# First tile: later splits of gate/up weights and later normalisation of the next x; last tile: the last down product and a transposition of heads behind the last scores

## What was changed

In the first tile the splits of the four last 512-column blocks of weights (blocks 4 to 7) move from behind chunks 2, 4, 6 and 8 to behind chunks 5, 7, 9 and 11 of VectorE's loop, and `normalise` for the next x moves from behind chunk 7 to behind chunk 15, the last. In the last tile `down` of group 6 and `transpose_heads(1)` move from group 6, ahead of the scores of group 7, to behind the loop of groups, after `weigh_values(6)` and ahead of `weigh_values(7)`.

```diff
@@ TensorE's program
-                    if grp < 6 or last and grp == 6:
+                    if grp < 6:
                         down(next(late))
...
-                    if grp == 6:
+                    if grp == 6 and not last:
                         transpose_heads(1)
                 if not last:
                     pe.wait_ge(S[1].free, pr.released(S[1]))
                     gate_up(0)
+                else:
+                    down(next(late))
+                    transpose_heads(1)
                 weigh_values(7)
@@ VectorE's program
-                    if t == 0 and k in (2, 4, 6, 8):
-                        split_gu(k // 2 + 3)
-                    if t == 0 and k == 7:
+                    if t == 0 and k in (5, 7, 9, 11):
+                        split_gu(k // 2 + 2)
+                    if t == 0 and k == CHUNKS - 1:
                         normalise()
```

## What the kernel has to compute

```python
x  = L0_attn_x                        # 16 x 256 x 128, float32
xn = layernorm(x)                     # over 128 columns, eps 1e-5
# attention: 16 heads of 8, causal, bucketed relative-position bias
sim  = q @ k.T + bias * SCALE + causal
attn = softmax(sim) @ v
a    = attn @ Wo.T + bo
# mixture of 8 experts, the 4 largest logits kept
logits  = xn @ router_weight.T + router_bias
combine = softmax over the top 4, 0 elsewhere
gate, up = split(xn @ gate_up_proj + gate_up_proj_bias)     # 256 each
act = (clip(up, -7, 7) + 1) * min(gate, 7) * sigmoid(1.702 * min(gate, 7))
f   = sum over experts of combine * (act @ down_proj + down_proj_bias)
return x + a + f
```

## The kernel as it stood

| what | value |
|---|---|
| median of 3 runs | 578.77 us (578.34 to 579.52) |
| profiled execution | 580.64 us, its span 578.8 us |
| TensorE busy | 538.7 us, 93% |
| VectorE busy | 484.8 us, 84% |
| ScalarE busy | 454.0 us, 78% |
| GpSimd busy | 225.2 us, 39% |
| granted TensorE clock, mean | 0.987 |

### Profiler output for the unedited kernel

The page is one execution under the profiler, slowest core; times in us unless marked ns, Lnnn a source line. Parts: engine busy times, 40 slices in busy tenths (PEclk is TensorE's granted clock), DMA queues, the critical chain, the costliest instruction groups (busy, mean ns, idle before and its releaser), DMA issues.

```text
span 578.8 us, 9893 instructions
## 1 busy us (share of the span) xinstructions
PE 538.7 (93%) x3594; PEld 332.5 (57%) x3594; DVE 484.8 (84%) x922; ACT 454.0 (78%) x724; POOL 225.2 (39%) x189
## 2 busy tenths in 40 slices
PE   4879999999999999999999999989999999999985
PEld 3645556655565655755566555656557565665542
DVE  4799797998879897997979989799888989699871
ACT  2775788887887878878888878879788788897771
POOL 6684432543235331544226432354224532154200
PEclk9998999999999999999999999999999999999995
DMA  6860007100061003500072000720025000620000
GB/s 187 292 239 18 4 1 255 57 1 3 33 233 46 3 2 133 178 1 3 2 236 75 1 3 2 255 56 2 2 62 221 12 2 2 194 100 1 4 1 19
DMA packets 27377, 42.56 MB, mean 74 GB/s; under 512 B 2504, under 2 KB 17920, under 8 KB 25152
## 3 DMA queue, kind: packets, MB, share of 16 engines
q1 hardware_dynamic: 27040, 41.77, 21.9%
q10 hardware_dynamic: 288, 0.16, 0.1%
HBM read 26.82 MB, written 2.25 MB: 50 GB/s over the span
## 4 chain that ended last, share of the span: by engine, by line
PE 60%; DVE 17%; ACT 15%; issue 6%; DMA 1%; SPq 1%; POOL 0%; ACTq 0%; DVEq 0%; POOLq 0%
PE y L428 15%; PE gate_up L370 8%; PE gate_up L372 7%; PE gate_up L371 7%; ACT probs L686 6%; PE values_misc L474 5%; DVE row_max L901 5%; DVE u_buf L891 3%; DVE probs L910 3%; PE values_misc L444 3%; DVE row_max L902 3%; PE scores L444 2%; PE values_misc L485 2%; DVE s_buf L896 2%; PE scores L463 2%
## 5 line engine op out<-in xcount | busy, mean ns | idle before, releaser
L1081 POOL TENSOR_TENSOR aw_buf<-s_buf,comb_all 128x512 f32<-128x512 f32 x128 | 168.2, 1314 | 257.4 <-DVE s_buf L896 179.7
L428 PE MATMUL y<-aw_buf,dn_t 128*128 128x512 f32 x256 | 138.2, 632 | 0.0
L370 PE MATMUL gate_up<-xn_hi,gu_lo 128*128 128x512 f32 x256 | 131.6, 514 | 4.8 <-ACT s_buf L662 3.3
L686 ACT ACTIVATE probs<-probs 128x768 f32<-128x768 f32 x128 | 106.6, 844 | 17.6 <-DVE probs L910 17.6
L896 DVE SCALAR_TENSOR_TENSOR s_buf<-s_buf,u_buf 128x512 f32<-128x512 f32 x128 | 111.8, 873 | 4.3
L662 ACT ACTIVATE s_buf<-gate_up,gate_bias 128x512 f32<-128x512 f32 x128 | 87.6, 685 | 23.2 <-PE gate_up L372 18.8
L372 PE MATMUL gate_up<-xn_hi,gu_hi 128*128 128x512 f32 x256 | 101.3, 396 | 0.0
L371 PE MATMUL gate_up<-xn_lo,gu_hi 128*128 128x512 f32 x256 | 101.0, 394 | 0.0
L668 ACT ACTIVATE u_buf<-gate_up,up_bias 128x512 f32<-128x512 f32 x128 | 87.7, 685 | 2.5 <-PE gate_up L372 2.5
L910 DVE TENSOR_TENSOR probs<-scores,bias 128x768 f32<-128x768 f32 x64 | 60.7, 949 | 16.5 <-PE scores L463 16.4
L632 ACT COPY values_misc<-bias 128x768 f32<-128x768 f32 x64 | 51.4, 804 | 24.4 <-DVE row_max L902 22.1
(11 more groups left out here) (116 smaller groups left out, 679.3 us busy)
## 6 DMA issues: line engine op xcount, KB each, us to landing
comb_all<-comb_dram SPq DMA_DIRECT2D x16, 1024.0 KB, 6.8
q_rows<-qk_hi SPq DMA_DIRECT2D x16, 256.0 KB, 6.0
k_rows<-qk_hi SPq DMA_DIRECT2D x16, 256.0 KB, 6.0
x_in<-in_x SPq DMA_DIRECT2D x8, 256.0 KB, 3.2
probs<-in_gu_t SPq DMA_DIRECT2D x8, 256.0 KB, 5.1
bias<-dist_dram SPq DMA_DIRECT2D x4, 512.0 KB, 6.1
q_rows<-qk_lo SPq DMA_DIRECT2D x8, 256.0 KB, 6.0
k_rows<-qk_lo SPq DMA_DIRECT2D x8, 256.0 KB, 5.5
```

What stands on the lines that cost most here:

```text
L370: nc.tensor.matmul(dst, lo, rhs_hi, start=True, stop=False)
L428: nc.tensor.matmul(Y.ps[:], dn_t[:, k, :], aw_buf[:, k % AW_SLOTS, :], start=False, stop=False).then_inc(slot_free, 1)
L686: nc.scalar.activation(p, p, ACT.Exp).then_inc(probs_ready, 1)
L1081: nc.gpsimd.tensor_tensor(aw_buf[:, k % AW_SLOTS, :], s_buf[:, k % SU_SLOTS, :], comb_all[:, k // 2, :], ALU.mult).then_inc(weighted, 1)
```

## A guess before measuring

It took VectorE to set the first tile's pace from about 24 to 42 us, then late xn_ready to delay the scores. Sum: -1.4 - 1.0 + 3.4 + 1.2 - 0.7 = +1.5 us, so 580.3 us, range 577.0 to 583.0.

## Measured

Slower: a run takes 0.87% more time than it did.

| | before | after |
|---|---|---|
| median | 578.9 us (6 runs, 578.34 to 580.73) | 583.82 us (6 runs, 583.39 to 585.72) |
| span of the profiled execution | 578.8 us | 583.5 us |
| TensorE busy | 538.7 us | 540.0 us |
| mean granted TensorE clock | 0.987 | 0.985 |

The ratio to the kernel before is 1.0087, 95% interval 1.0064 to 1.011: slower, by 4.9 us of medians.

The account below looks back on a forecast made before the run.

Parts of the forecast that it names:

- mechanism for the loss: First tile: late xn_ready holds SyncE's load of x and first negated maxima; scores +3.4 us, likely second clock drop +1.2 us.
- mechanism for the gain in the first tile: About 24 to 42 us: two splits leave VectorE's path, -1.4 us; shorter waits may keep TensorE's clock up, -1.0 us.
- the gain in the last tile: Last tile: down product and transposition fill TensorE's 1.87 us wait for probabilities, last scores start earlier, about -0.7 us.
- the stall: First tile's end: negated maxima land 2.7 to 3.3 us after xn_ready, scores start near 71.5 us, +3.4 us.
- half of a clock drop avoided near 43 us: First tile: shorter TensorE waits keep the clock up, some 2 us back; half counted, -1.0 us.
- The clock behind the stall: Behind the first tile's stall: TensorE idles about 3 us, so a second clock drop is likely, +1.2 us.

## Looking back

### Why the prediction was right in its direction and wrong in its gain and its sizes

It forecast 580.3 us, 1.5 us slower, in the range 577.0 to 583.0. Measured were 583.82 us, 4.9 us slower and outside its range. Its mechanism for the loss holds, with both of its terms sized too low. Its mechanism for the gain in the first tile failed, and the gain in the last tile was sized too low.

**The main cause.** SyncE's program waits for `xn_ready`, the semaphore that VectorE raises when the next x is normalised, ahead of its load of x and of the first load of negated maxima behind it. With the normalisation behind the last chunk, that semaphore rises at 68.3 instead of 44.4 us, the maxima are issued at 68.74 us and the first probability scores start at 71.79 instead of 68.12 us; TensorE idles and its clock then falls. With nothing altered but SyncE's order in the first tile, so that the maxima no longer stood behind that wait, the kernel took 577.85 us, 0.9964 of the kernel before where the changed one took 1.0087: all of the loss was gone, with the normalisation as late as ever. The prediction had named this chain. From the start of the last activation to the first scores it took 2.71 us before, 4.33 us with SyncE's order changed, 5.85 us with the maxima ahead of x but still behind the wait, and 7.13 us after the change. So of the 4.4 us of stall 1.6 belong to TensorE's own wait for the late x, 1.5 to SyncE's wait and 1.3 to the 256 KB of x in front, each read from one execution.

**The stall was sized too low.** The forecast was +3.4 us from the end of the chunks to the first scores; the traces show +4.4 us (3.67 us later at the scores, 0.75 us earlier at the last activation). It had taken about the middle of each range: a normalisation of 1.1 to 2.1 us and 2.7 to 3.3 us from xn_ready to the scores. Both came out near or beyond the upper end, 1.99 us (GpSimd was busy beside it, as it had been before) and 3.49 us (68.30 to 71.79): 0.4 us to the issue, 2.81 us to landing behind the 256 KB of x, 0.25 us more to the scores. With the maxima ahead of x but still behind the wait, TensorE's idle time for them was 1.45 instead of 2.72 us, and the ratio 1.004.

**The clock behind the stall was sized too low.** The forecast was +1.2 us for a second drop that it called likely, without a working for the size. The drop came and cost 2.65 us: from the first to the third group's scores 8.09 instead of 5.44 us. That idleness brought it is shown by the kernel with 15 unused products on TensorE where it had stood idle: its clock stayed at 1.00, the same stretch took 5.44 us, and the time fell to 580.67 us, ratio 1.0045. The page "TensorE: Matmul & The Clock Gate" of the Trainium skill, section "What's actually happening", says that a monitor sets the array's clock "based on how busy the PE has been recently" and that it has the levels 1.2 and 2.4 GHz. The trace agrees: the granted clock was 0.62 and 0.53 of 2.4 GHz in the windows behind the hole, a mix of both levels and nearly the lower one.

**The gain ahead of it was not there.** This is the step that failed outright. The forecast was -1.4 us, because three late splits ran ahead of the row maximum that releases TensorE at 42 us and only one would be left there, and -1.0 us for half of a clock drop avoided near 43 us. In the changed kernel the products that this maximum releases started at 42.91 us, 0.82 us later than before:

```profile
42.09 0.45 PE L444 MATMUL values_misc<-k_rows,q_rows 31*128 31x256 f32 x4 [1.04 <-ACT values_misc L632]
```

The last activation of the loop still came 0.75 us earlier, but by then the normalisation (2.08 us in the kernel before) had left the loop too. The clock fell all the same (0.78 and 0.80 at 38 to 46 us, against 0.81 and 0.76 at 42 to 50 us before).

Two kernels differ in the places of the splits alone: the new order of the last tile with the old splits (ratio 0.9969) and with the new ones (0.9985). In both profiled executions the clock held through the first tile. From the first chunk of the loop to that release it took 18.56 us with the old places (23.29 to 41.85) and 18.18 with the new (22.85 to 41.03), a gain of 0.38 us and not 1.4. From there to the first scores it took 24.53 and 25.60 us, so that the whole way was 43.09 us with the old places and 43.78 with the new: the gain was given back, and 0.7 us with it. The prediction counted the path only up to 42 us. The two splits that leave it there come back behind it: with the new places VectorE ran splits at 41.21, 48.16 and 53.28 us, with the old ones only at 46.08. VectorE has no wait that either timeline lists from 27 to 60 us, so an operation put off within that stretch is still in its way. That a split can even be free where it stood is in the rows at 26 us. Before, a split ran there and the row maximum followed without a wait; after the change VectorE waited 0.51 us in its place:

```profile
26.18 0.69 DVE L931 TENSOR_TENSOR gu_lo<-probs,gu_hi 128x512 fp32r<-128x512 f32 x1
...
26.86 0.69 DVE L904 TENSOR_REDUCE row_max<-values_misc 128x2 f32<-128x512 f32 x1 [0.51 <-PE values_misc L444]
```

The size of a split was misread as well: of the three ahead of the release, the one at 32.19 us took 1.78 us in the kernel before, and not about 0.68. The neighbour is a part of this. While GpSimd works beside it VectorE's operations take longer here, so that taking one out can let another be held up in its place. Clips of the up half, 0.42 us in the kernel before where nothing disturbs them, took 1.54 and 1.16 us after the change:

```profile
27.78 2.72 POOL L1084 TENSOR_TENSOR aw_buf<-s_buf,comb_all 128x512 f32<-128x512 f32 x2 [4.29 <-DMA comb_all<-comb_dram]
27.80 1.54 DVE L894 TENSOR_SCALAR u_buf<-u_buf 128x512 f32<-128x512 f32 x1
...
31.48 1.29 POOL L1084 TENSOR_TENSOR aw_buf<-s_buf,comb_all 128x512 f32<-128x512 f32 x1
31.90 1.16 DVE L894 TENSOR_SCALAR u_buf<-u_buf 128x512 f32<-128x512 f32 x1
```

The page "SBUF — State Buffer" of the Trainium skill, section "SBUF: two separate sides", says that VectorE and GpSimd share a pair of ports under an exclusive lock: of a VectorE instruction in a two-port mode or with two inputs in SBUF and a GpSimd instruction, the one that starts first keeps the pair for its whole length, and the other waits. These rows agree in time: the clips started 0.02 and 0.42 us behind a product of GpSimd, and the second ended 0.29 us behind the end of its product (33.06 against 32.77 us). No row says which ports a clip used. Also, a chunk now has to wait for its own weights (TensorE idle for 0.26 us at 37.73 us, released by a split). How the missing gain divides among these causes stays open; each reading is of one execution, and the intervals of the two kernels overlap.

**The last tile was sized too low.** The forecast was -0.7 us for a down product and a transposition moved into the time in which TensorE waits for the last probabilities. The traces show -1.6 us: 0.49 us by the earlier start of the last weighing of values, and 1.1 us behind it, where the transpositions ran at the full clock. By itself the new order gave 0.9969 (0.9946 to 0.9992), about 1.8 us. The prediction had counted the filled gap but not what it does for the clock.

Sum of what the traces show: -0.75 + 4.42 + 2.65 - 1.60 = +4.7 us, against 4.9 us of medians. The forecast had -2.4 + 3.4 + 1.2 - 0.7 = +1.5 us. Of the 3.2 us between them 1.65 are the gain that wasn't there, 1.0 the stall and 1.45 the clock behind it, less 0.9 us that the last tile gave back.

### What to carry to other kernels

When a producer is moved later, list every program that waits for its semaphore, and for each read what stands behind that wait: a queue that issues in program order holds up all later loads, also those that have nothing to do with it, and here that cost more of the stall (2.8 us) than the direct consumer (1.6 us). An idle stretch of TensorE is to be priced with the clock behind it, 2.65 us here beside 4.4 us of stall; and a few products moved from a full place into a gap can win more than their own time at the end of a kernel. When an operation is moved later on an engine that never waits, look where it lands: put off within the same stretch it is still on the path, and 1.4 us counted for two such moves were not there at the first scores.

### What the runs showed of the hardware

- The clock fell in the first tile of the changed kernel at 40 us, though no single idle time of TensorE ahead of it, from 35 us on, was above 0.81 us; in the window 34 to 38 us it was busy for 2.82 of 4 us. With the new order of the last tile alone TensorE was busy for only 2.32 of 4 us in that window and 2.98 in the next, and the clock held at 1.00.
- The same program differs between executions, and its times go with the mean clock: the 48 single times of the kernel before beside the experiments spread over 6.4 us (576.7 to 583.1 us), the fastest at mean clocks of 0.995 and 0.996, the slowest at 0.981.
- A load of 16 KB issued right behind one of 256 KB on the same queue took 2.81 us to land; with the 16 KB in front, the products that need it started 2.19 us after the issue began (67.37 to 69.56 us). Each is one load.
